# ELU of a graph-attention block: the negative part made by GpSimd instead of ScalarE, with new instruction orders and PSUM banks

### What does this kernel compute?

```python
def _gat_heads(x, adj, W, a):
    Wh = jnp.einsum('bnf,hfo->bhno', x, W)
    f1 = jnp.einsum('bhno,ho->bhn', Wh, a[:, :O])
    f2 = jnp.einsum('bhno,ho->bhn', Wh, a[:, O:])
    e = f1[:, :, :, None] + f2[:, :, None, :]
    e = jnp.where(e > 0, e, LEAKY_ALPHA * e)
    e = jnp.where(adj[None, None] > 0, e, NEG_INF)
    attn = jax.nn.softmax(e, axis=-1)
    return jnp.einsum('bhnm,bhmo->bhno', attn, Wh)

h = jax.nn.elu(_gat_heads(enc_inputs, adj, W_heads, a_heads))
h = jnp.transpose(h, (0, 2, 1, 3)).reshape(B, N, -1)
out = _gat_heads(h, adj, W_out[None], a_out[None])[:, 0]
out = jax.nn.elu(out)
ffn = jnp.maximum(out @ w1 + b1, 0.0) @ w2 + b2
y = ffn + out
...   # layer norm of y with gamma, beta; then layer norm of x + that
```

### Which lines change?

The negative part of ELU was `relu(1 - exp(w))` by ScalarE, and VectorE then made `max(w, 0) - neg`. Now GpSimd makes `min(exp(w), 1) - 1` in place and VectorE takes `max(w, that)`. This is done for the 16 tiles `w` of the first layer and the 4 tiles `o` of the second. The steps `w_neg` and `o_neg` leave ScalarE's list, `w_min` and `o_min` enter GpSimd's. The lists of all engines and the table of banks are written anew. GpSimd's steps `bias_rows(1)` and `bias_rows(2)` now stand ahead of its second norm and `wout_lo`. TensorE's set of products is the same, in another order.

```diff
@@ -20,22 +20,21 @@
 
 
 BANK = {
...
+    ('r', 1, 1): 5, ('g', 2): 0, ('g', 3): 4, ('r', 3, 1): 4, ('r', 2, 0): 7, ('r', 2, 1): 3, ('r', 3, 0): 0,
 }
...
+            def w_min(g, h):
+
+                i = item(g, h)
+                s = (i - 1) % ELU_SLOTS
+                pool.wait_ge(w_exp_done, i)
+                nc.gpsimd.tensor_scalar(elu_w[:, s, :], elu_w[:, s, :], 1.0, -1.0, ALU.min,
+                                     ALU.add).then_inc(w_min_done, 1)
+
+            def o_min(g):
+
+                pool.wait_ge(o_exp_done, g + 1)
+                nc.gpsimd.tensor_scalar(elu_o[:, g % 2, :], elu_o[:, g % 2, :], 1.0, -1.0, ALU.min,
+                                     ALU.add).then_inc(o_min_done, 1)
+
...
-            wheads_lo(1), wheads_lo(2), wheads_lo(3), xt_lo(1), xt_lo(2), bias_rows(0), norm(0, 0), norm(0, 1)
-            norm(0, 2), norm(0, 3), xt_lo(3), wout_lo(0), wout_lo(1), norm(1, 0), norm(1, 1), wout_lo(2), wout_lo(3)
-            h_lo(0, 0), h_lo(0, 1), h_lo(0, 2), norm(1, 2), u2_lo(), h_lo(0, 3), norm(1, 3), norm(2, 0), h_lo(1, 0)
-            h_lo(1, 1), norm(2, 1), norm(2, 2), norm(2, 3), h_lo(1, 2), h_lo(1, 3), bias_rows(1), h_lo(2, 0)
-            h_lo(2, 1), norm(3, 0), h_lo(2, 2), bias_rows(2), norm2(0), norm(3, 1), h_lo(2, 3), norm(3, 2)
-            norm(3, 3), w12_lo(0), w12_lo(1), h_lo(3, 0), norm2(1), h_lo(3, 1), h_lo(3, 2), norm2(2), o_lo(0)
-            out_res(0), residual(0), o_lo(1), residual(1), rstd1(0, 0), out_res(1), out_res(2), o_lo(2), rstd1(1, 0)
-            residual(2), rstd2(0, 0), rstd2(1, 0), rstd1(2, 0), residual(3), rstd1(3, 0), rstd1(3, 1), rstd2(2, 0)
-            rstd2(3, 0), rstd2(3, 1)
+            wheads_lo(1), wheads_lo(2), wheads_lo(3), xt_lo(1), xt_lo(2), bias_rows(0), bias_rows(1), norm(0, 0)
+            norm(0, 1), norm(0, 2), bias_rows(2), wout_lo(0), wout_lo(1), norm(0, 3), w_min(0, 0), xt_lo(3)
+            w_min(0, 1), norm(1, 0), u2_lo(), norm(1, 1), h_lo(0, 0), w_min(0, 2), w_min(0, 3), h_lo(0, 1)
+            h_lo(0, 2), norm(1, 2), wout_lo(2), wout_lo(3), w_min(1, 0), w_min(1, 1), norm(1, 3), h_lo(0, 3)
+            norm(2, 0), w_min(1, 2), h_lo(1, 0), h_lo(1, 1), norm(2, 1), norm(2, 2), w_min(1, 3), w_min(2, 0)
+            norm(2, 3), h_lo(1, 2), h_lo(1, 3), w_min(2, 1), h_lo(2, 0), w_min(2, 2), h_lo(2, 1), norm(3, 0)
+            w_min(2, 3), norm2(0), norm(3, 1), h_lo(2, 2), h_lo(2, 3), w_min(3, 0), norm(3, 2), norm(3, 3)
+            w12_lo(0), w12_lo(1), norm2(1), h_lo(3, 0), w_min(3, 1), w_min(3, 2), w_min(3, 3), h_lo(3, 1)
+            h_lo(3, 2), o_min(0), o_min(1), norm2(2), o_lo(0), o_lo(1), out_res(0), out_res(1), residual(0)
+            o_min(2), residual(1), rstd1(0, 0), o_lo(2), o_min(3), residual(2), rstd1(1, 0), out_res(2), rstd2(0, 0)
+            rstd2(1, 0), rstd1(2, 0), residual(3), rstd1(3, 0), rstd1(3, 1), rstd2(2, 0), rstd2(3, 0), rstd2(3, 1)
...
-            def w_neg(g, h):
-
-                i = item(g, h)
-                s = (i - 1) % ELU_SLOTS
-                act.wait_ge(w_exp_done, i)
-                nc.scalar.activation(elu_w[:, s, :], elu_w[:, s, :], ACT.Relu, scale=-1.0,
-                                     bias=1.0).then_inc(w_neg_done, 1)
...
-            def o_neg(g):
-                act.wait_ge(o_exp_done, g + 1)
-                nc.scalar.activation(elu_o[:, g % 2, :], elu_o[:, g % 2, :], ACT.Relu, scale=-1.0,
-                                     bias=1.0).then_inc(o_neg_done, 1)
...
+            w_exp(3, 0), exps(3, 3), leaky2(1), pt_hi(3, 1), pt_hi(3, 2), exps2(1), h_hi(3, 0), f2_cols(2, 0)
+            pt_hi(3, 3), v_hi(1, 0), v_hi(1, 1), v_hi(2, 0), pt2_hi(0), v_hi(2, 1), w_exp(3, 1), w_exp(3, 2)
+            f2_cols(2, 1), w_exp(3, 3), pt2_hi(1), leaky2(2), h_hi(3, 2), h_hi(3, 3), o_exp(0), exps2(2), o_exp(1)
+            o_hi(0), o_hi(1), f2_cols(3, 0), f2_cols(3, 1), pt2_hi(2), leaky2(3), v_hi(3, 0), v_hi(3, 1), g_hi(0)
+            exps2(3), o_exp(2), norm2(3), pt2_hi(3), o_hi(2), g_hi(1), o_exp(3), o_hi(3), g_hi(2), g_hi(3)
...
-                dve.wait_ge(w_neg_done, i)
+                dve.wait_ge(w_min_done, i)
                 if h in HI_ON_DVE:
                     if i > HT_SLOTS:
                         for mc in range(NC):
                             dve.wait_ge(po_done[mc], i - HT_SLOTS)
-                    nc.vector.scalar_tensor_tensor(out=flat(ht[0][:, (i - 1) % HT_SLOTS, :, :]),
-                                                   in0=bank[BANK["w", g, h]][:, :], scalar=0.0, in1=elu_w[:, s, :],
-                                                   op0=ALU.max, op1=ALU.subtract).then_inc(h_hi_dve, 1)
-                nc.vector.scalar_tensor_tensor(out=elu_w[:, s, :], in0=bank[BANK["w", g, h]][:, :], scalar=0.0,
-                                               in1=elu_w[:, s, :], op0=ALU.max, op1=ALU.subtract).then_inc(w_elu_done, 1)
+                    nc.vector.tensor_tensor(flat(ht[0][:, (i - 1) % HT_SLOTS, :, :]), bank[BANK["w", g, h]][:, :],
+                                            elu_w[:, s, :], ALU.max).then_inc(h_hi_dve, 1)
+                nc.vector.tensor_tensor(elu_w[:, s, :], bank[BANK["w", g, h]][:, :], elu_w[:, s, :],
+                                        ALU.max).then_inc(w_elu_done, 1)
 
...
             def o_elu(g):
-                dve.wait_ge(o_neg_done, g + 1)
-                nc.vector.scalar_tensor_tensor(out=elu_o[:, g % 2, :], in0=bank[BANK["o", g]][:, :], scalar=0.0,
-                                               in1=elu_o[:, g % 2, :], op0=ALU.max, op1=ALU.subtract).then_inc(o_elu_done, 1)
+                dve.wait_ge(o_min_done, g + 1)
+                nc.vector.tensor_tensor(elu_o[:, g % 2, :], bank[BANK["o", g]][:, :], elu_o[:, g % 2, :],
+                                        ALU.max).then_inc(o_elu_done, 1)
 
...
```

More of the change, by code:

```diff
@@ L173, in gat_block @@
                                   "t_ready", "pt_hi_done", "pt_lo_done"))
-        w_ready, w_exp_done, w_neg_done, w_elu_done, h_hi_done, h_lo_done = (
-            sem(f"{s}") for s in ("w_ready", "w_exp_done", "w_neg_done", "w_elu_done", "h_hi_done", "h_lo_done"))
+        w_ready, w_exp_done, w_min_done, w_elu_done, h_hi_done, h_lo_done = (
+            sem(f"{s}") for s in ("w_ready", "w_exp_done", "w_min_done", "w_elu_done", "h_hi_done", "h_lo_done"))
         po_done = [sem(f"po{mc}_done") for mc in range(NC)]
@@ L181, in gat_block @@
                                   "t2_ready", "pt2_hi_done", "pt2_lo_done"))
-        o_ready, o_exp_done, o_neg_done, o_elu_done, o_hi_done, o_lo_done, o_res_done = (
-            sem(f"{s}") for s in ("o_ready", "o_exp_done", "o_neg_done", "o_elu_done", "o_hi_done", "o_lo_done",
+        o_ready, o_exp_done, o_min_done, o_elu_done, o_hi_done, o_lo_done, o_res_done = (
+            sem(f"{s}") for s in ("o_ready", "o_exp_done", "o_min_done", "o_elu_done", "o_hi_done", "o_lo_done",
                                   "o_res_done"))
@@ L647, in _ @@
             pe.wait_ge(rows_made, 1)
[L648 to L672, removed]
@@ L673, in _ @@
-            ffn_out(2, 1), r_open(3, 0), ffn_out(3, 0), r_open(3, 1), ffn_out(3, 1)
+            a_rows(0), a_rows(1), a_rows(2), project_a(1, 0), project_a(0, 0), a_rows(3), project_b(1, 0)
+            project_a(0, 1), project_a(1, 1), a_rows(4), project_b(0, 0), project(0, 0), project_a(3, 0)
+            project(0, 1), project_a(3, 1), project_a(2, 0), project_a(2, 1), project_b(3, 0), project_b(2, 0)
+            project(0, 2), project(0, 3), f_rows(0), f_rows(1), f_turned(0), f2_spread(0, 0), f2_spread(0, 1)
@@ new lines, in _ @@
+            f2_spread(0, 2), f2_spread(0, 3), project(1, 0), project(1, 1), project(1, 2), project(1, 3)
+            project(2, 0), f_turned(1), f2_spread(1, 0), transpose(0, 0), transpose(0, 1), f2_spread(1, 1)
+            project(2, 1), attend(0, 0), transpose(0, 2), attend(0, 1), project(2, 2), transpose(0, 3), attend(0, 2)
+            project(2, 3), f2_spread(1, 2), project(3, 0), transpose(1, 0), transpose(1, 1), attend(0, 3)
+            attend(1, 0), attend(1, 1), f2_spread(1, 3), f_rows(2), project(3, 1), project(3, 2), transpose(1, 2)
@@ new lines, in _ @@
+            f_turned(2), project(3, 3), f2_spread(2, 0), project_out(0, 0, 0), project_out(0, 0, 1), f2_spread(2, 1)
+            attend(1, 2), project_out(0, 1, 0), f2_spread(2, 2), project_out(0, 1, 1), transpose(1, 3)
+            project_out(0, 0, 2), project_out(0, 0, 3), f2_spread(2, 3), project_out(0, 1, 2), transpose(2, 0)
+            f_rows(3), attend(1, 3), attend(2, 0), transpose(2, 1), project_out(0, 1, 3), project_out(1, 0, 0)
+            project_out(1, 0, 1), transpose(2, 2), attend(2, 1), f2_spread(3, 0), f2_spread(3, 1), f_turned(3)
@@ new lines, in _ @@
+            attend(2, 2), transpose(2, 3), scores2(0), project_out(1, 1, 0), project_out(1, 0, 2), f2_spread(3, 2)
+            attend(2, 3), project_out(1, 0, 3), project_out(1, 1, 1), project_out(2, 0, 0), project_out(1, 1, 2)
```

(103 more changed lines are left out.)

### Where does the old version spend its time?

The page is one execution under the profiler, slowest core; times in us unless marked ns, Lnnn a source line. Parts: engine busy times, 40 slices in busy tenths (PEclk is TensorE's granted clock), DMA queues, the critical chain, the costliest instruction groups (busy, mean ns, idle before and its releaser), DMA issues. The chain is left out here.

```text
span 121.5 us, 2597 instructions; the slowest of 8 cores (120.9 to 122.5 us)
## 1 busy us (share of the span) xinstructions
PE 110.2 (91%) x804; PEld 103.3 (85%) x804; DVE 95.4 (79%) x313; ACT 101.2 (83%) x262; POOL 78.9 (65%) x94
## 2 busy tenths in 40 slices
PE   5999899999999999999999999999999999999000
PEld 5877588889889979999999999999999999998000
DVE  6699999989976887767883937584692969999961
ACT  4543899999999999999999999999999995645240
POOL 6529451532999855497149959678746967677780
PEclk9999999999999999999999999999999999999955
DMA  3999995000110000000000000000000000000505
GB/s 87 200 280 328 300 251 205 5 3 0 45 41 5 0 0 0 3 0 5 0 3 3 5 0 0 0 0 5 0 0 0 0 8 0 3 0 0 173 3 170
DMA packets 3513, 6.47 MB, mean 53 GB/s; under 512 B 406, under 2 KB 1452, under 8 KB 3372
## 3 DMA queue, kind: packets, MB, share of 16 engines
q1 hardware_dynamic: 3460, 6.30, 17.9%
q10 hardware_dynamic: 40, 0.02, 0.2%
HBM read 5.27 MB, written 1.05 MB: 52 GB/s over the span
## 5 line engine op out<-in xcount | busy, mean ns | idle before, releaser
L364 POOL TENSOR_TENSOR att<-att,inv 128x512 f32<-128x512 f32 x16 | 16.6, 1041 | 19.6 <-DVE inv L1051 19.6
L379 POOL TENSOR_TENSOR ht_lo<-elu_w,ht_hi 128x512 fp32r<-128x512 f32 x15 | 19.2, 1291 | 4.1 <-ACT ht_hi L678 3.8
L572 PE MATMUL bank<-wo_hi,ht_hi 128*128 128x258 f32 x64 | 18.7, 293 | 0.0
L461 PE MATMUL bank<-pt_hi,proj_hi 128*128 128x256 f32 x64 | 18.5, 289 | 0.0
L572 PE MATMUL bank<-wo_lo,ht_hi 128*128 128x258 f32 x64 | 18.1, 283 | 0.0
L461 PE MATMUL bank<-pt_lo,proj_hi 128*128 128x256 f32 x64 | 18.0, 282 | 0.0
L572 PE MATMUL bank<-wo_hi,ht_lo 128*128 128x258 f32 x64 | 18.0, 282 | 0.0
L461 PE MATMUL bank<-pt_hi,proj_lo 128*128 128x256 f32 x64 | 18.0, 281 | 0.0
L751 ACT ACTIVATE att<-att,negmax 128x256 f32<-128x256 f32 x32 | 17.4, 598 | 0.0
L1043 DVE CUSTOM_DVE_ANT_0 att<-bank,mask 128x256 f32<-128x256 f32 x32 | 12.1, 420 | 3.2 <-ACT bank L741 3.2
L741 ACT ACTIVATE bank<-bank,f1c 128x256 f32<-128x256 f32 x32 | 13.6, 535 | 0.1
(11 more groups left out here) (146 smaller groups left out, 377.2 us busy)
## 6 DMA issues: line engine op xcount, KB each, us to landing
x_buf<-in_x_t SPq DMA_DIRECT2D x4, 256.0 KB, 7.3
raw_a<-in_w_heads SPq DMA_DIRECT2D x4, 256.0 KB, 6.1
raw_b<-in_w_out SPq DMA_DIRECT2D x1, 1024.0 KB, 7.0
x_buf<-in_x_rows SPq DMA_DIRECT2D x4, 256.0 KB, 5.3
out_y<-raw_a SPq DMA_DIRECT2D x8, 128.0 KB, 2.0
raw_a<-in_w_b SPq DMA_DIRECT2D x1, 513.0 KB, 3.8
elu_w<-in_adj SPq DMA_DIRECT2D x1, 256.0 KB, 7.7
raw_a<-in_gamma_beta SPq DMA_DIRECT2D x1, 256.0 KB, 5.9
```

The source lines that it names most:

```text
L364: nc.gpsimd.tensor_tensor(att[:, s, :, :], att[:, s, :, :], inv[:, s, :].unsqueeze(2).broadcast_to([P, NC, N]), ALU.mult).then_inc(probs_d ...
L379: nc.gpsimd.tensor_tensor(flat(ht[1][:, s, :, :]), elu_w[:, (i - 1) % ELU_SLOTS, :], flat(ht[0][:, s, :, :]), ALU.subtract).then_inc(h_lo_ ...
L461: mm = nc.tensor.matmul(ps, lhs(a, i), rhs(b, i), start=(start and i == 0 and j == 0), stop=(last_stop and i == n - 1 and j == 2))
L572: mm = nc.tensor.matmul(ps[:, 0:OX], ht[s][:, slot, oc, mc * P:(mc + 1) * P], wo[t][:, k, :], start=(k == 0 and j == 0), stop=(k == KC - 1 ...
```

### How long did it take before?

| | us |
|---|---|
| time, median of 3 runs (lowest to highest) | 125.54 (124.57 to 125.56) |
| spans of the 8 cores in the profiled execution | 120.9 to 122.5 |
| span of the core that the page shows | 121.5 |
| busy on that core: PE, DVE, ACT, POOL | 110.2, 95.4, 101.2, 78.9 |
| mean granted clock of TensorE, die 0 and die 1 | 0.975, 0.975 |

### Faster or slower?

Slower: a run takes 10.8% more time than it did.

The changed kernel takes 138.60 us (median of 5 runs, 138.45 to 138.73) where the kernel before took 125.27 us in the same comparison (5 runs, 124.57 to 125.56). The ratio is 1.108, with a 95% interval of 1.100 to 1.116: 13.3 us slower. The spans of the 8 cores are 133.7 to 135.7 us instead of 120.9 to 122.5.

The account below looks back on a forecast made before the run. TensorE was taken to bound the kernel, busy 60 of 60 us from 36 to 96 us. 125.54 + 2 (new TensorE waits) - 0.5 (tail) = 127.0 us, 8 in 10 between 123.8 and 131.5.

Parts of the forecast that it names:

- the price of the pass: GpSimd's new pass over 128x512: 1.04 to 1.29 us each, up to about 1.7 us possible; 16 passes add 16.6 us at 1.04.
- 2 us of new TensorE waits: Estimated 2 us added because norms or low parts come late to TensorE, with GpSimd nearly full from 36 to 96 us.
- The same count: GpSimd's busy time from 36 to 96 us: 57 of 60 us at 1.04 us a pass, 61 at 1.29.
- ScalarE's relief: Taking 16 passes or 11.8 us, and four more in the second layer, from ScalarE shortens nothing directly.
- The strongest way to the other side: Pass under 1.0 us in GpSimd's gaps, earlier high parts, tail 2 us shorter: 123.6 us; faster by over 1% had 0.29.
- the tail: VectorE's work after TensorE's last matmul, 4.00 of 4 us busy; the new orders were to give back 0.5 us.
- one more crossing per ELU: Each ELU crosses engines once more, a reason for late norms or low parts within the 2 us of TensorE waits.
- waits that stay: GpSimd's norms waited 19.6 us for VectorE's inverses, waits that an in-order list cannot wholly fill.

### Why was the prediction wrong?

The direction was right and the size was not: 127.0 us was forecast, with 131.5 as the upper end, and 138.6 came out.

**Main cause.** The new GpSimd pass, `min(exp, 1) - 1` over 128x512 by tensor_scalar, takes 1.93 us, and 20 of them, 38.3 us, fill GpSimd: from 36 to 96 us it is busy 59.56 of 60 us instead of 42.18, and TensorE, which was busy all 60 us and issued 489 matmuls there, issues 421. With nothing changed in the new kernel but the form of this pass (VectorE's one pass takes over what it leaves out, in the same 0.68 to 0.69 us), the core with the median span took 134.8 us at 1.93 us a pass, 126.1 at 1.49, 122.6 at 1.07, and 122.5 with no pass at all (121.2 in the kernel before). The first of these steps is one for one with GpSimd's saved time (8.7 against 8.8 us). So some 12 us of the loss go with the pass and about 1 us with the new lists and banks. That time on GpSimd costs even where nobody waits for its result was seen in the kernel before: 18 passes of the same kind on a spare tile, one directly ahead of each low part, raised its time by a ratio of 1.186.

**The step that failed: the price of the pass.** The prediction took 1.04 us from the norm and 1.29 us from the low-part subtraction, both tensor_tensor, and named 1.7 us as the most possible, from the one tensor_scalar of the profile (0.93 us for 256 columns, one operation). Then it built the sum on the low prices, at which GpSimd is about full and no more, and put 2 us of new TensorE waits for it. The row of the tensor_scalar was the one of the same instruction, and pointed higher than the others: the one-operation form measured 1.49 us at 512 columns, and the second operation, which the row did not have, added 0.44. The same count with 1.93 us gives 42.2 + 16 x 1.93 - 1.7 = 71.4 us of work in 60, 11.4 us too much, and 125.5 + 11.4 = 136.9 us. With 1.49 us it gives 4.3 us too much, and that kernel's median core was 4.9 us over the one before. So the count held in these lists; the price in it was 0.6 to 0.9 us too low, 16 times. Even the 1.7 us that the prediction named gives 67.7 us of work and 133.2 us, outside its range, so the range did not cover its own upper price. With the price went the wait: the 2 us of new TensorE waits were in fact a new bound, GpSimd in place of TensorE.

The Trainium skill, GPSIMD Engine Reference, section Engine selection, says that on GpSimd one-input elementwise work is roughly at line rate while two-input work is about half as fast as VectorE's. In these runs the order was the reverse, and the measurement decides: the one-input tensor_scalar took 1.49 and 1.93 us, the tensor_tensor with a broadcast second operand 1.07.

**What held: TensorE bounds the kernel before, so ScalarE's relief shortens nothing.** Full as ScalarE was (59.66 of 60 us), taking 14 us from it without giving them to GpSimd left the median core at 122.5 us, no faster than before. This was seen in the new lists only; the old ones were not run without the relus. The strongest way to the other side, a cheap pass with early high parts and a short tail, 123.6 us, did not come either: even without any pass these lists took 126.09 us.

**What held: the tail.** The prediction gave 0.5 us back after the last matmul. From the start of the last matmul to the start of VectorE's last instruction the kernel before has 112.14 to 118.60 us, 6.46 us; the changed one, on its slowest core, 126.78 to 132.81, 6.03 us:

```profile
112.14 0.28 PE L461 MATMUL bank<-w_lo,rt_hi 128*128 128x256 f32 x1
118.60 0.54 DVE L1186 TENSOR_SCALAR raw_a<-bank,mv,rs 128x256 f32<-128x256 f32 x1 [0.72 <-POOL rs L433]
...
126.78 0.28 PE L476 MATMUL bank<-w_lo,rt_hi 128*128 128x256 f32 x1
132.81 0.54 DVE L1186 TENSOR_SCALAR raw_a<-bank,mv,rs 128x256 f32<-128x256 f32 x1 [0.89 <-POOL rs L446]
```

So 0.4 us came back, and the kernel without any GpSimd pass has the same 6.03. It is the last matmul that moved, from 112.1 to 126.8 us.

**What did not hold: one more crossing per ELU, and waits that stay.** The crossing was named as a reason for late operands. With the crossing kept and the pass at 1.07 us, cores were as fast as with no pass. In these lists it is the queue in front of GpSimd that makes operands late, not the hand-over: GpSimd was idle 0.1 us in all ahead of the 20 passes of 1.93 us. The prediction also let the norms keep part of their 19.6 us of waiting for VectorE's inverses; 3.9 us of it were left.

**What was not foreseen: the new lists cost something by themselves, and more with the relu back.** Without any pass they are about 1.3 us slower per core than the old ones. With the relu back on ScalarE directly behind each exp they took 128.0 to 129.1 us per core, though GpSimd had no pass; whether the lists or that placing is to blame stays open.

### What carries over to other kernels?

Moving work from an engine that is full, but that the bounding engine never waits for, won nothing here, and it lost as soon as the work exceeded the spare time of the engine that received it. So the price there decides, and it is to be taken from a row of the same instruction form, with the same number of operations, before one of a cheaper form; where no such row exists, the range should reach to the time that the highest price gives. Count the busy time of the receiving engine in the stretch where the work lands. In the new lists, 55 of 60 us busy was free, and from 60 of 60 each microsecond taken off the pass came back whole until TensorE was the limit again. This is no limit of the engine that holds in any order: in the old lists the spare passes, each directly ahead of a low part, cost 23 us with GpSimd busy 53.3 of 60 us. So look as well at what stands behind the new work in the list, and who waits for that. If GpSimd has to do such a step, a tensor_tensor with a broadcast constant was cheaper than a tensor_scalar, and a min or add that VectorE's two-operation pass has room for cost nothing there.
